# First experts' tail of a two-layer block: the next layer's weights are fetched among the experts, and TensorE sums five of eight token tiles instead of four

## The chip, the cores and the metric

One Trainium2 chip, of which the program uses one core. The metric is the time of one execution on the device, in microseconds (us); a kernel's time is the median of its runs.

## The reference

Two layers over 1,024 tokens of width 256, in 32-bit floats; every part is added onto the running sum `x`:

```python
x = x + _L0_attn_ref(_layernorm(x), ...)      # causal attention, 16 heads
x = x + _L0_ffn_ref(_layernorm(x), ...)       # 48 experts, top 8 of each token
x = x + _L1_attn_ref(_layernorm(x), ...)      # gated delta rule, 32 heads
x = x + _L1_ffn_ref(_layernorm(x), ...)       # 16 experts, top 2, and a shared one
```

The change lies at the end of the second line and in the layer norm that opens the third. There a token's result is the weighted sum of the rows that its eight experts made:

```python
y = out[flat_e, jnp.minimum(pos_c, CAP - 1)]
w = flat_w * valid.astype(flat_w.dtype)
final = jnp.zeros_like(x).at[tok].add(y * w[:, None])
```

## The kernel before, in words

The program is a row of blocks, one per stage. In each block every engine (TensorE, VectorE, ScalarE, GpSimd, SyncE) has an instruction list of its own, written by hand and gone through strictly in order; semaphores tie the lists together, and all engines meet at a block's end. The tokens stand in eight tiles of 128 (`TT` = 8, `P` = 128), a tile's row is 256 wide (`D`).

`experts0_phase` (L885 on) is the block of the first experts. GpSimd gathers token rows by index (`rows_in`, L621), TensorE turns them (L974) and multiplies them with an expert's weights (L985, L994), ScalarE and VectorE make the activation (L1109, L1049), ScalarE copies the results out (L1115), and GpSimd scatters them into a scratch tensor in DRAM (`y_dram`, "ranked_scratch" in the profile, L957), ordered by token and rank. SP's queue brings the experts' weights (`weights_in`, L616 and L617), 18 experts ahead. Among the experts ScalarE also makes diagonal matrices (`diagonals`, L1120): `diag[i][:, r, :]` has the weights of rank r of one tile on its diagonal; one set of eight per odd tile, at experts 0, 4, 8 and 12.

Then comes the tail, in which the change lies. When all scatters have landed, SP fetches for each tile the rows of ranks 0 to 3 (L945, semaphore `low[t]`) and ScalarE's queue those of ranks 4 to 7 (L1137, `high[t]`), 512 KB each, in the order of the tiles; behind them, on SP's queue, come the next layer's first weights, the call `behind(sp)` (L946), which is `DeltaWeights.first_in` (L1172 to L1175): two slabs `w`, the convolution's weights `cw`, a norm's weights `nw` and a slab `wo`.

Each tile's eight rows are summed onto `x`. VectorE takes the even tiles with eight dependent multiply-adds (its `combine`, L1070). TensorE takes the odd ones: eight matmuls of a diagonal with the rows, added up in a PSUM bank (its `combine`, L1016; each stands as two instructions in the trace), and VectorE adds the bank to `x` (`add`, L1076). Behind each pair of tiles follows the layer norm: `moments` (L1080 to L1087) on VectorE, the power -0.5 of the variance on GpSimd (L964), `normal` (L1092) on VectorE, the turning on TensorE (`norm_turn`, L1024) and a copy on ScalarE (`keep_turned`, L1140). `normal` and `norm_turn` of a pair are placed one pair later, so that GpSimd's power is covered:

```python
            for i in range(TT // 2):
                combine(2 * i)
                if i:
                    normal(i - 1)
                add(2 * i + 1)
                moments(i)
            normal(TT // 2 - 1)
```

The block after it begins with matmuls of `xn_t` with the slab `w` (L1547).

Of the kernel before, what the change touches and what calls it, by code (L numbers as in the profile page):

```python
# [9 lines left out]
ALU = mybir.AluOpType  # L10
# [3 lines left out]
P = 128  # L14
T = 1024
TT = T // P
D = 256
# [562 lines left out]
TOPK = 8  # L580
# [8 lines left out]
AHEAD = 12  # L589
EARLY = 2  # L590
QUAD = 4
QB0 = 32
NONE = 1 << 14

# [290 lines left out]
def experts0_phase(nc, x, xn, xn_t, ident, weight, gu_t, down_t, xn_dram, y_dram, buffers, cleared, behind):  # L885
# [3 lines left out]
    with ExitStack() as ctx:  # L889
        m = Memory(nc, ctx, "e0")  # L890
# [5 lines left out]
        xt_ps = [m.ps(f"xt_ps{i}", [P, 512]) for i in range(2)]  # L896
        gu_bank = [m.ps(f"gu_ps{i}", [P, 512]) for i in range(2)]
        gu_ps = [b[0:INTER, :] for b in gu_bank]
        acc_bank = m.ps("acc", [P, 512])
        y_ps = [m.ps(f"y_ps{i}", [P, 512]) for i in range(3)]  # L900
# [1 line left out]
        xt_mm, xt_c, gu_mm, silu_s, h_s, y_mm, y_c = (m.sem("xt_mm"), m.sem("xt_c"), m.sem("gu_mm"), m.sem("silu_s"),  # L902
                                                      m.sem("h_s"), m.sem("y_mm"), m.sem("y_c"))
        rows = buffers.rows
        diag = [m.sb(f"diag{i}", [P, TOPK, P]) for i in range(TT // 2)]
        stats = m.sb("stats", [P, TT, 6])
        mv = m.sb("mv", [P, TT, 2])
        var = m.sb("var", [P, TT])
# [5 lines left out]
        stats_s, mv_s, var_s, power_s, rstd_s = (m.sem("stats_s"), m.sem("mv_s"), m.sem("var_s"), m.sem("power_s"),  # L914
                                                 m.sem("rstd_s"))
        xn_s, turn_mm, turn_c = m.sem("xn_s"), m.sem("turn_mm"), m.sem("turn_c")
        acc = [b[:, 0:D] for b in (acc_bank, xt_ps[0], xt_ps[1], y_ps[2])]
        norm_ps = [gu_bank[0], gu_bank[1], y_ps[0], y_ps[1]]
        ranked = y_dram.rearrange("(t r p) d -> t p r d", r=TOPK, p=P)
        HALF = TOPK // 2  # L920
# [16 lines left out]
        @block.sync  # L937
        def _(sp):
            for e in range(EW, EK):
                sp.wait_ge(y_mm, e - EW + 2)  # L940
                buffers.weights_in(sp, e, gu_t, down_t)
            for i in range(AHEAD):
                sp.wait_ge(sent[i], 16 * NTILE // AHEAD)
            for t in range(TT):
                sp.dma_start(rows[t][:, 0:HALF, :], ranked[t][:, 0:HALF, :]).then_inc(low[t], 16)  # L945
            behind(sp)  # L946

        @block.gpsimd
        def _(pool):
# [18 lines left out]
        def _(pe):  # L968
# [36 lines left out]
                    down(e - 1)  # L1005
            down(EK - 1)

            def combine(t):
                i = t // 2
                pe.wait_ge(diag_s, i + 1)  # L1010
                for r in range(TOPK):
                    if r == 0:
                        pe.wait_ge(low[t], 16)
                    if r == HALF:
                        pe.wait_ge(high[t], 16)
                    mm = pe.matmul(acc[i], diag[i][:, r, :], rows[t][:, r, :], start=(r == 0), stop=(r == TOPK - 1),  # L1016
                                   skip_group_check=True)
                mm.then_inc(acc_mm, 1)

            def norm_turn(i):  # L1020
                pe.wait_ge(xn_s, 2 * i + 2)
                for k in range(KD):
                    for t in (2 * i, 2 * i + 1):
                        mm = pe.transpose(norm_ps[i][:, k * 2 * P + t % 2 * P:][:, 0:P], xn[:, t, k * P:(k + 1) * P], ident[:, :])  # L1024
                mm.then_inc(turn_mm, 1)

            pe.wait_ge(y_c, NTILE)
            for i in range(TT // 2):
                combine(2 * i + 1)
                if i:  # L1030
                    norm_turn(i - 1)
            norm_turn(TT // 2 - 1)

        @block.vector
        def _(dve):
# [35 lines left out]
                                             ALU.mult, ALU.add).then_inc(used, 1)  # L1071
                    done += 1

            def add(t):
                dve.wait_ge(acc_mm, t // 2 + 1)
                dve.tensor_tensor(x[:, t, :], x[:, t, :], acc[t // 2], ALU.add).then_inc(summed, 1)  # L1076

            def moments(i):
                dve.wait_ge(used, done)
                dve.bn_stats(stats[:, 2 * i, :], x[:, 2 * i, :]).then_inc(stats_s, 1)  # L1080
                dve.wait_ge(summed, i + 1)
                dve.bn_stats(stats[:, 2 * i + 1, :], x[:, 2 * i + 1, :]).then_inc(stats_s, 1)
                for t in (2 * i, 2 * i + 1):
                    dve.wait_ge(stats_s, t + 1)
                    dve.bn_aggr(mv[:, t, :], stats[:, t, :]).then_inc(mv_s, 1)
                dve.wait_ge(mv_s, 2 * i + 2)
                dve.tensor_scalar(var[:, 2 * i:2 * i + 2], mv[:, 2 * i:2 * i + 2, 1], LN_EPS, None, ALU.add).then_inc(var_s, 1)  # L1087

            def normal(i):
                dve.wait_ge(rstd_s, i + 1)  # L1090
                for t in (2 * i, 2 * i + 1):
                    dve.tensor_scalar(xn[:, t, :], x[:, t, :], mv[:, t, 0:1], rstd[:, t:t + 1],  # L1092
                                      ALU.subtract, ALU.mult).then_inc(xn_s, 1)

            for i in range(TT // 2):
                combine(2 * i)
                if i:
                    normal(i - 1)
                add(2 * i + 1)
                moments(i)  # L1100
            normal(TT // 2 - 1)

        @block.scalar
        def _(act):
# [11 lines left out]

            def diagonals(i):
                for r in range(TOPK):
                    n = (2 * i + 1) * TOPK + r
                    ins = act.activation(diag[i][:, r, :], ident[:, :], ACT.Copy, scale=weight[:, n:n + 1])  # L1120
                ins.then_inc(diag_s, 1)

            kept = 0
            for e in range(EK):
                silu(e)
                if e % 4 == 0 and e < 2 * TT:
                    diagonals(e // 4)
                while kept < NTILE and last_expert(kept) < e:
                    keep(kept)
                    kept += 1  # L1130
# [1886 lines left out]
```

## Time and profile before

| | us |
|---|---|
| three timed runs: median (lowest to highest) | 1669.9 (1666.23 to 1676.31) |
| the profiled execution, its own time | 1677.43 |
| its span, first to last instruction | 1675.6 |
| VectorE busy over the span | 1156.0 |
| TensorE busy over the span | 1406.2 |

The profile shows one execution, with every instruction's start and duration counted from the span's start. PE is TensorE, PEld its weight loads, DVE VectorE, ACT ScalarE, POOL GpSimd; SPq and ACTq are DMA issues of SyncE and ScalarE. In brackets behind a timeline row stands how long the engine was idle before it, and what ended that. An L with a number is a line of the kernel before.

### The profile page before, as it was taken

Reading aid. Unit: us, or ns where it says so; the run is one execution under the profiler, and the core shown is the slowest. Engines: PE = TensorE matmul, PEld = TensorE weight load, DVE = VectorE, ACT = ScalarE, POOL = GpSimd, SP = SyncE. Lnnn points to the kernel's source line nnn. Section 1 sums busy time; section 2 is a strip of 40 time slices with the busy share of each in tenths; the row PEclk is TensorE's granted clock in tenths of the full one; section 3 lists DMA queues with packets and bytes.
Section 4 is the critical chain, followed back from the end, with each engine's and each line's share of the span. In section 5 each row is a group of like instructions: output and inputs, shape, how many; then the busy total and the mean of one; then the engine's idle time right before and its main releaser. Section 6 shows DMA issues by size and latency. Waiting matters only on the chain. (4 is left out here: it accounts for less than half of the span.)

```text
span 1675.6 us, 38381 instructions
## 1 busy us (share of the span) xinstructions
PE 1406.2 (84%) x14345; PEld 999.1 (60%) x14345; DVE 1156.0 (69%) x2350; ACT 822.9 (49%) x2163; POOL 782.8 (47%) x1118
## 2 busy tenths in 40 slices
PE   5988994189545899999999999999999999976675
PEld 2543342066422567777777677777777777765465
DVE  6887126923475788888888788888887888833623
ACT  3334871043132466665665565665665666632122
POOL 5100000177213366467567467566566566543443
PEclk9999996589877999999999899999999999987788
DMA  8200005066723464565565464654555555331884
GB/s 280 74 2 2 2 1 157 1 199 211 256 58 66 114 148 122 149 177 125 160 156 131 128 160 122 162 153 144 139 157 148 119 160 148 99 107 57 241 253 130
DMA packets 249433, 218.72 MB, mean 131 GB/s; under 512 B 88770, under 2 KB 224962, under 8 KB 247200
## 3 DMA queue, kind: packets, MB, share of 16 engines
q1 hardware_dynamic: 234992, 192.41, 42.7%
q0 software_dynamic: 5712, 15.60, 2.8%
q10 hardware_dynamic: 8544, 8.26, 1.6%
q8 instruction: 115, 1.88, 0.5%
q14 instruction: 70, 0.57, 0.1%
HBM read 133.85 MB, written 82.25 MB: 129 GB/s over the span
## 5 line engine op out<-in xcount | busy, mean ns | idle before, releaser
L1825 DVE SCALAR_TENSOR_TENSOR d_conv<-d_big,all_cw,d_conv 128x1023 f32<-128x1023 f32 (+2 forms) x192 | 245.4, 1278 | 45.6 <-ACT d_conv L2067 43.6
L1547 PE MATMUL d_big<-all_xn_t,all_w 128*128 128x512 f32 x512 | 252.6, 624 | 18.7 <-DVE d_conv L1825 11.9
L1547 PEld LDWEIGHTS d_big<-all_xn_t,all_w 128*128 128x128 f32 x512 | 93.8, 198 | 101.4 <-issue 88.2
L2166 ACT COPY d_ys<-d_big 128x128 f32<-128x128 f32 x256 | 61.0, 266 | 177.7 <-PE d_big L1715 139.8
L2301 POOL TENSOR_TENSOR d_y<-d_y,all_xn 128x256 f32<-128x256 f32 x128 | 96.9, 757 | 107.3 <-DVE d_y L1977 89.5
L1753 PE MATMUL d_big<-all_wo,d_yt 128*128 128x256 f32 x512 | 125.5, 391 | 13.8 <-DVE d_yt L1902 13.8
L2258 POOL TENSOR_TENSOR d_vs<-d_vs,d_sv 128x1024 f32<-128x1024 f32 x32 | 61.2, 1912 | 135.6 <-DMA d_vs<-turned_v_scratch 134.3
L1686 PE MATMUL d_big<-all_w,all_xn_t 128*128 128x256 f32 x512 | 122.6, 383 | 0.0
L1753 PEld LDWEIGHTS d_big<-all_wo,d_yt 128*128 128x128 f32 x512 | 96.9, 197 | 26.3 <-issue 14.4
L1876 DVE SCALAR_TENSOR_TENSOR d_AI<-d_big,d_b_col,d_decay 128x256 f32<-128x256 f32 x256 | 104.3, 474 | 2.0 <-PE d_big L1560 1.2
L1686 PEld LDWEIGHTS d_big<-all_w,all_xn_t 128*128 128x128 f32 x512 | 93.7, 190 | 17.7 <-issue 7.2
L347 DVE TENSOR_REDUCE a_neg_max<-a_big 128x1 f32<-128x128 f32 (+7 forms) x128 | 90.3, 752 | 14.6 <-PE a_big L276 14.5
L2067 ACT ACTIVATE d_conv<-d_big,all_cw 128x1024 f32<-128x1024 f32 x64 | 71.4, 1116 | 53.4 <-PE d_big L1547 51.5
L1560 PE MATMUL d_big<-d_kq 128*128 128x256 f32 x256 | 76.9, 427 | 13.1 <-DVE d_AI L1876 12.9
L522 ACT ACTIVATE a_probs<-a_big 128x512 f32<-128x512 f32 (+3 forms) x192 | 77.0, 513 | 20.5 <-PE a_big L444 18.4
L1952 DVE SCALAR_TENSOR_TENSOR d_rv<-d_big,l_cols,d_vs 128x128 f32<-128x128 f32 x224 | 68.1, 346 | 26.6 <-PE d_big L1695 25.3
L1964 DVE SCALAR_TENSOR_TENSOR d_S<-d_S,l_gamma,d_big 128x128 f32<-128x128 f32 x192 | 57.9, 343 | 39.1 <-PE d_big L1724 38.9
L2173 ACT ACTIVATE d_junk<-d_y 128x128 f32<-128x128 f32 x256 | 79.1, 309 | 10.3 <-POOL d_y L2301 4.9
L2157 ACT ACTIVATE d_o<-d_big,l_cols 128x128 f32<-128x128 f32 x224 | 70.3, 368 | 22.4 <-ACT d_junk L2173 12.7
L1733 PE MATMUL d_big<-d_ys,d_AI 128*128 128x128 f32 x512 | 80.3, 280 | 0.0
L1715 PEld LDWEIGHTS d_big<-d_rv,d_Y 128*128 128x128 f32 x448 | 65.9, 190 | 20.2 <-DVE d_rv L1952 9.9
L2286 POOL TENSOR_TENSOR d_blk_ty<-d_blk_ty,d_blk_p 128x15 f32<-128x15 f32 (+7 forms) x240 | 68.8, 287 | 18.8
(436 smaller groups left out, 3483.2 us busy)
## 6 DMA issues: line engine op xcount, KB each, us to landing
turned_kq_scratch<-d_turned SPq DMA_DIRECT2D x32, 512.0 KB, 3.8
d_kq_tok<-turned_kq_scratch SPq DMA_DIRECT2D x128, 128.0 KB, 3.1
turned_v_scratch<-d_vs SPq DMA_DIRECT2D x16, 1024.0 KB, 4.1
d_vs<-turned_v_scratch SPq DMA_DIRECT2D x64, 256.0 KB, 5.6
grouped_y_scratch<-d_yx SPq DMA_DIRECT2D x32, 512.0 KB, 3.7
d_yx<-grouped_y_scratch SPq DMA_DIRECT2D x128, 128.0 KB, 3.1
all_w<-in_L_attn_W_qkvz SPq DMA_DIRECT2D x16, 768.0 KB
l_hold<-in_L_ffn_gate_up_proj SPq DMA_DIRECT2D x48, 192.0 KB, 3.5
```

Of the source, the lines that this page charges most:

```text
L347: dve.tensor_reduce(neg_max[:, h, q:q + 1], score_buf[(h * TT + q) % NBUF][:, :, :].rearrange("p c n -> p (c n)")[:, 0:(q + 1) * P], AX.X, ...
L522: act.activation(probs[:, n % NPB, off:512], bank[n % NST][:, off:512], ACT.Exp).then_inc(exp_done, 1)
L1547: mm = pe.matmul(big[0][:, c, :], w_sb[par][:, k, n * DK:(n + 1) * DK], xn_t[:, k, c * 512:(c + 1) * 512], start=(k == 0), stop=(k == KD - 1))
L1560: mm = pe.matmul(bank[6 + i % 2][:, (t % 2) * 256:(t % 2) * 256 + 256], kq[par][:, 0, t * P:(t + 1) * P], kq[par][:, :, t * P:(t + 1) * P] ...
L1686: mm = pe.matmul(bank[6 + i % 2][:, (t % 2) * 256:(t % 2) * 256 + 256], xn_t[:, k, t * P:(t + 1) * P], w_sb[par][:, k, 4 * DK:6 * DK], sta ...
L1733: mm = pe.matmul(bank[5][:, h * DK:(h + 1) * DK], AI[par][:, h * TT + t, 1, :], ys[:, h, :], start=True, stop=True, skip_group_check=True)
L1753: mm = pe.matmul(bank[6 + i][:, r * 256:r * 256 + 256], yt[:, (2 * i + r) * GR + h, :], wo_sb[:, h, :], start=(h == 0), stop=(h == GR - 1) ...
L1825: dve.scalar_tensor_tensor(conv[:, sh:T], src[:, 0:T - sh], cw[:, bass.ds(g, 1), COLUMN_OF[j], 3 - sh], conv[:, sh:T], ALU.mult, ALU.add). ...
L1876: ins = dve.scalar_tensor_tensor(AI[par][:, h * TT + t, :, :], bank[6 + i % 2][:, (t % 2) * 256:(t % 2) * 256 + 256].rearrange("p (a i) -> ...
L2067: act.activation(conv[:, :], big[0][:, :, :].rearrange("p c n -> p (c n)"), ACT.Copy, scale=cw[:, bass.ds(g, 1), COLUMN_OF[j], 3]).then_in ...
L2173: act.activation(junk[:, :], y[:, t, h, :], ACT.Square, accum_out=ss2[:, i:i + 1]).then_inc(s["sq2_s"], 1)
L2301: pool.tensor_tensor(part, part, zs[:, t, :], ALU.mult).then_inc(s["yg_s"], 1)
```

## The change

It has two parts. In SP's list `behind(sp)` moves ahead of the wait for the scatters and of the row transfers. And the tiles are shared out by a new tuple `BY_PE`: TensorE sums tiles 1, 3, 4, 5 and 7, VectorE 0, 2 and 6. For the fifth tile there is a fifth set of diagonals, made at expert 16, and the first accumulation bank is used a second time, once VectorE has read it (`summed`). `moments` waits for its additions ahead of its first instruction, where it waited ahead of its second. TensorE's and VectorE's lists of the tail are written out.

```diff
@@ -589,6 +589,7 @@
 AHEAD = 12
 EARLY = 2
 QUAD = 4
+BY_PE = (1, 3, 4, 5, 7)
 QB0 = 32
 NONE = 1 << 14
 
@@ -902,7 +903,7 @@
         xt_mm, xt_c, gu_mm, silu_s, h_s, y_mm, y_c = (m.sem("xt_mm"), m.sem("xt_c"), m.sem("gu_mm"), m.sem("silu_s"),
                                                       m.sem("h_s"), m.sem("y_mm"), m.sem("y_c"))
         rows = buffers.rows
-        diag = [m.sb(f"diag{i}", [P, TOPK, P]) for i in range(TT // 2)]
+        diag = [m.sb(f"diag{i}", [P, TOPK, P]) for i in range(len(BY_PE))]
         stats = m.sb("stats", [P, TT, 6])
         mv = m.sb("mv", [P, TT, 2])
         var = m.sb("var", [P, TT])
@@ -914,7 +915,7 @@
         stats_s, mv_s, var_s, power_s, rstd_s = (m.sem("stats_s"), m.sem("mv_s"), m.sem("var_s"), m.sem("power_s"),
                                                  m.sem("rstd_s"))
         xn_s, turn_mm, turn_c = m.sem("xn_s"), m.sem("turn_mm"), m.sem("turn_c")
-        acc = [b[:, 0:D] for b in (acc_bank, xt_ps[0], xt_ps[1], y_ps[2])]
+        acc = [b[:, 0:D] for b in (acc_bank, xt_ps[0], xt_ps[1], y_ps[2], acc_bank)]
         norm_ps = [gu_bank[0], gu_bank[1], y_ps[0], y_ps[1]]
         ranked = y_dram.rearrange("(t r p) d -> t p r d", r=TOPK, p=P)
         HALF = TOPK // 2
@@ -939,11 +940,11 @@
             for e in range(EW, EK):
                 sp.wait_ge(y_mm, e - EW + 2)
                 buffers.weights_in(sp, e, gu_t, down_t)
+            behind(sp)
             for i in range(AHEAD):
                 sp.wait_ge(sent[i], 16 * NTILE // AHEAD)
             for t in range(TT):
                 sp.dma_start(rows[t][:, 0:HALF, :], ranked[t][:, 0:HALF, :]).then_inc(low[t], 16)
-            behind(sp)
 
         @block.gpsimd
         def _(pool):
@@ -1005,9 +1006,11 @@
                     down(e - 1)
             down(EK - 1)
 
-            def combine(t):
-                i = t // 2
+            def combine(i):
+                t = BY_PE[i]
                 pe.wait_ge(diag_s, i + 1)
+                if i == 4:
+                    pe.wait_ge(summed, 1)
                 for r in range(TOPK):
                     if r == 0:
                         pe.wait_ge(low[t], 16)
@@ -1025,11 +1028,15 @@
                 mm.then_inc(turn_mm, 1)
 
             pe.wait_ge(y_c, NTILE)
-            for i in range(TT // 2):
-                combine(2 * i + 1)
-                if i:
-                    norm_turn(i - 1)
-            norm_turn(TT // 2 - 1)
+            combine(0)
+            combine(1)
+            norm_turn(0)
+            combine(2)
+            norm_turn(1)
+            combine(3)
+            combine(4)
+            norm_turn(2)
+            norm_turn(3)
 
         @block.vector
         def _(dve):
@@ -1071,14 +1078,15 @@
                                              ALU.mult, ALU.add).then_inc(used, 1)
                     done += 1
 
-            def add(t):
-                dve.wait_ge(acc_mm, t // 2 + 1)
-                dve.tensor_tensor(x[:, t, :], x[:, t, :], acc[t // 2], ALU.add).then_inc(summed, 1)
-
-            def moments(i):
+            def add(i):
+                t = BY_PE[i]
+                dve.wait_ge(acc_mm, i + 1)
+                dve.tensor_tensor(x[:, t, :], x[:, t, :], acc[i], ALU.add).then_inc(summed, 1)
+
+            def moments(i, added):
                 dve.wait_ge(used, done)
+                dve.wait_ge(summed, added)
                 dve.bn_stats(stats[:, 2 * i, :], x[:, 2 * i, :]).then_inc(stats_s, 1)
-                dve.wait_ge(summed, i + 1)
                 dve.bn_stats(stats[:, 2 * i + 1, :], x[:, 2 * i + 1, :]).then_inc(stats_s, 1)
                 for t in (2 * i, 2 * i + 1):
                     dve.wait_ge(stats_s, t + 1)
@@ -1092,13 +1100,22 @@
                     dve.tensor_scalar(xn[:, t, :], x[:, t, :], mv[:, t, 0:1], rstd[:, t:t + 1],
                                       ALU.subtract, ALU.mult).then_inc(xn_s, 1)
 
-            for i in range(TT // 2):
-                combine(2 * i)
-                if i:
-                    normal(i - 1)
-                add(2 * i + 1)
-                moments(i)
-            normal(TT // 2 - 1)
+            combine(0)
+            add(0)
+            moments(0, 1)
+            combine(2)
+            normal(0)
+            add(1)
+            moments(1, 2)
+            add(2)
+            normal(1)
+            combine(6)
+            add(3)
+            moments(2, 4)
+            add(4)
+            normal(2)
+            moments(3, 5)
+            normal(3)
 
         @block.scalar
         def _(act):
@@ -1116,14 +1133,14 @@
 
             def diagonals(i):
                 for r in range(TOPK):
-                    n = (2 * i + 1) * TOPK + r
+                    n = BY_PE[i] * TOPK + r
                     ins = act.activation(diag[i][:, r, :], ident[:, :], ACT.Copy, scale=weight[:, n:n + 1])
                 ins.then_inc(diag_s, 1)
 
             kept = 0
             for e in range(EK):
                 silu(e)
-                if e % 4 == 0 and e < 2 * TT:
+                if e % 4 == 0 and e < 4 * len(BY_PE):
                     diagonals(e // 4)
                 while kept < NTILE and last_expert(kept) < e:
                     keep(kept)
```

What moves, as the lists of instructions tell it. On TensorE, the tail before (e0_acc, e0_xt_ps and e0_y_ps2 are the banks of the sums, L1016; L1024 are the transposes of a normalised pair):

```order
L1016 MATMUL e0_acc<-l0_hold,e0_diag0 128x256 x8
L1016 MATMUL e0_xt_ps0<-l0_hold,e0_diag1 128x256 x8
L1024 MATMUL e0_gu_ps0<-all_ident,all_xn 128x128 x4
L1016 MATMUL e0_xt_ps1<-l0_hold,e0_diag2 128x256 x8
L1024 MATMUL e0_gu_ps1<-all_ident,all_xn 128x128 x4
L1016 MATMUL e0_y_ps2<-l0_hold,e0_diag3 128x256 x8
```

and the same place of the change:

```order
L1019 MATMUL e0_acc<-l0_hold,e0_diag0 128x256 x8
L1019 MATMUL e0_xt_ps0<-l0_hold,e0_diag1 128x256 x8
L1027 MATMUL e0_gu_ps0<-all_ident,all_xn 128x128 x4
L1019 MATMUL e0_xt_ps1<-l0_hold,e0_diag2 128x256 x8
L1027 MATMUL e0_gu_ps1<-all_ident,all_xn 128x128 x4
L1019 MATMUL e0_y_ps2<-l0_hold,e0_diag3 128x256 x8
L1019 MATMUL e0_acc<-l0_hold,e0_diag4 128x256 x8
```

The first six rows are alike, but diagonals 2 and 3 now belong to tiles 4 and 5 (before: 5 and 7), and a seventh, tile 7, stands behind them, ahead of the transposes of the third pair.

On VectorE, from the second of its own tiles on (L1077 is a tile's eight multiply-adds, L1084 the addition of a sum of TensorE, L1100 the normalisation, L1095 the variance), the change has:

```order
L1077 SCALAR_TENSOR_TENSOR all_x<-l0_hold,l0_weight,all_x 128x256 x8
L1100 TENSOR_SCALAR all_xn<-all_x,e0_mv,e0_rstd 128x256 x2
L1084 TENSOR_TENSOR all_x<-all_x,e0_xt_ps0 128x256
L1089 BN_STATS e0_stats<-all_x 128x6
L1090 BN_STATS e0_stats<-all_x 128x6
L1093 BN_AGGR e0_mv<-e0_stats 128x2 x2
L1095 TENSOR_SCALAR e0_var<-e0_mv 128x2
L1084 TENSOR_TENSOR all_x<-all_x,e0_xt_ps1 128x256
L1100 TENSOR_SCALAR all_xn<-all_x,e0_mv,e0_rstd 128x256 x2
```

Where the variance was followed by the next eight multiply-adds, there now stands the addition of tile 4 (e0_xt_ps1), and the normalisation of tiles 2 and 3 behind it.

On SP's queue, behind the last expert's weights, the change has:

```order
L1189 DMA all_w0<-in_L1_attn_W_qkvz 128x2x768
L1189 DMA all_w1<-in_L1_attn_W_qkvz 128x2x768
L1190 DMA all_cw<-in_L1_attn_conv_weight 128x16x16
L1191 DMA all_nw<-in_L1_attn_norm_weight 128x1
L1192 DMA all_wo<-in_L1_attn_W_out 128x2x256
L947 DMA l0_hold<-ranked_scratch 128x4x256 x8
```

Before, the last of these rows stood ahead of the five others.

## Rows read from the trace of the kernel before

**Rows 1.** The timeline, SP's queue, in the tail: start, duration, queue, line, transfer.

```profile
432.13 13.61 SPq L945 DMA_DIRECT2D l_hold<-ranked_scratch  x8
445.79 4.33 SPq L1172 DMA_DIRECT2D all_w<-in_L_attn_W_qkvz  x2
...
463.57 0.43 SPq L1175 DMA_DIRECT2D all_wo<-in_L_attn_W_out  x1
```

**Rows 2.** The timeline, ScalarE: the last copy of the tail.

```profile
468.78 0.58 ACT L1140 COPY all_xn_t<-e_y_ps 128x512 f32<-128x512 f32 x1 [2.82 <-PE e_y_ps L1024]
```

**Rows 3.** The timeline, TensorE's matmuls in the tail, and the next stage's first.

```profile
440.82 5.15 PE L1016 MATMUL e_acc<-l_hold,e_diag 128*128 128x256 f32 x16 [12.39 <-DMA l_hold<-ranked_scratch]
446.82 3.69 PE L1016 MATMUL e_xt_ps<-l_hold,e_diag 128*128 128x256 f32 x16 [0.85 <-DMA l_hold<-ranked_scratch]
452.33 0.66 PE L1024 MATMUL e_gu_ps<-all_ident,all_xn 128*128 128x128 f32 x4 [1.82 <-DVE all_xn L1092]
452.83 3.69 PE L1016 MATMUL e_xt_ps<-l_hold,e_diag 128*128 128x256 f32 x16
458.50 0.66 PE L1024 MATMUL e_gu_ps<-all_ident,all_xn 128*128 128x128 f32 x4 [1.98 <-DVE all_xn L1092]
459.42 4.09 PE L1016 MATMUL e_y_ps<-l_hold,e_diag 128*128 128x256 f32 x16 [0.26 <-DMA l_hold<-ranked_scratch]
...
467.63 1.11 PE L1024 MATMUL e_y_ps<-all_ident,all_xn 128*128 128x128 f32 x4 [2.30 <-DVE all_xn L1092]
474.37 2.05 PE L1547 MATMUL d_big<-all_xn_t,all_w 128*128 128x512 f32 x2 [5.62 <-PEq L40]
```

**Rows 4.** Stretches: length, each engine's busy time (instructions), granted clock, DMA share, GB/s.

```profile
405.00:410.00 5.00, 5.00 (x41) 3.67 (x40) 1.91 (x6) 1.72 (x6) 3.86 (x4) 1.00 0.31 105
440.00:442.00 2.00, 1.18 (x3) 1.03 (x4) 1.39 (x3) 0.00 (x0) 0.00 (x0) 0.50 1.10 348
446.00:466.00 20.00, 13.16 (x60) 10.06 (x60) 18.90 (x54) 1.75 (x3) 2.56 (x3) 1.00 0.99 308
466.00:468.00 2.00, 0.37 (x2) 0.37 (x3) 0.77 (x3) 0.00 (x0) 0.69 (x1) 0.92 0.00 0
```

**Rows 5.** The timeline, VectorE in the tail.

```profile
446.01 0.42 DVE L1076 TENSOR_TENSOR all_x<-all_x,e_acc 128x256 f32<-128x256 f32 x1 [4.55 <-PE e_acc L1016]
446.35 0.42 DVE L1080 BATCH_NORM_STATS2 e_stats<-all_x 128x6 f32<-128x256 f32 x1
...
447.35 0.17 DVE L1087 TENSOR_SCALAR e_var<-e_mv 128x2 f32<-128x2 f32 x1
447.43 4.20 DVE L1070 SCALAR_TENSOR_TENSOR all_x<-l_hold,l_weight,all_x 128x256 f32<-128x256 f32 x8
451.54 0.73 DVE L1092 TENSOR_SCALAR all_xn<-all_x,e_mv,e_rstd 128x256 f32<-128x256 f32 x2
452.19 0.42 DVE L1076 TENSOR_TENSOR all_x<-all_x,e_xt_ps 128x256 f32<-128x256 f32 x1
...
465.86 0.17 DVE L1087 TENSOR_SCALAR e_var<-e_mv 128x2 f32<-128x2 f32 x1
466.84 0.73 DVE L1092 TENSOR_SCALAR all_xn<-all_x,e_mv,e_rstd 128x256 f32<-128x256 f32 x2 [0.81 <-POOL e_rstd L964]
```

**Rows 6.** The timeline: the last gather (GpSimd) and its transposes (TensorE).

```profile
411.75 0.98 POOL L621 DMA_INDIRECT l_hold<-tokens_scratch,l_tok  x1 [0.30 <-issue]
...
422.37 0.44 PE L974 MATMUL e_xt_ps<-all_ident,l_hold 128*128 128x128 f32 x2
```

**Rows 7.** DMA issues: the gathers, count, median us from issue to landing.

```profile
l_hold<-tokens_scratch,l_tok POOLq DMA_INDIRECT x36, 3.8
```

**Rows 8.** The timeline, ScalarE: the activations of experts 12, 16 and 20.

```profile
365.50 0.25 ACT L1109 ACTIVATE e_act_g<-e_gu_ps 96x96 f32<-96x96 f32 x1 [0.68 <-PE e_gu_ps L985]
...
372.72 0.25 ACT L1109 ACTIVATE e_act_g<-e_gu_ps 96x96 f32<-96x96 f32 x1 [0.68 <-PE e_gu_ps L985]
...
379.68 0.25 ACT L1109 ACTIVATE e_act_g<-e_gu_ps 96x96 f32<-96x96 f32 x1 [0.67 <-PE e_gu_ps L985]
```


## Prediction

> **What bounds the kernel now.** I read the order of instructions first, then the timeline of the stretch that the change touches, engine by engine, and last the transfers. The stretch is the end of the first experts: from 432.13 us, when the gathered rows begin to be fetched [rows 1], to 469.36, when ScalarE ends its last copy (468.78 + 0.58) [rows 2]; the next stage's first matmul starts at 474.37 [rows 3]. That is 42 us of a span of 1675.6, so no part of the change can move the time by more than a few us.
>
> In that stretch VectorE sets the end. From 446.00 to 466.00 it is busy 18.90 of 20 us; TensorE 13.16 [rows 4]. Its rows show a period: eight dependent multiply-adds for an even tile (4.20 us), the normalisation of the pair before (0.73), one addition of TensorE's odd tile (0.42), moments, variance, and at once the next even tile [rows 5]. After the first even tile it idles 4.55 us for TensorE's first sum, and at the end 0.81 for GpSimd's power [rows 5]. In between VectorE waits for nobody. TensorE waits for VectorE: its transposes stand behind 1.82 and 1.98 us of idle time that the normalised tiles end [rows 3].
>
> The transfers run at full share meanwhile (1.10 and 348 GB/s at 440 us) and nothing moves from 466 to 468 [rows 4]. TensorE waits for rows only 0.85 us at 446.82 and 0.26 at 459.42 [rows 3]; VectorE, after the first tile, never.
>
> **The change, part by part.**
>
> *The next layer's loads go ahead of the rows.* Five transfers, by their shapes 2 x 768 + 128 + 0.5 + 256 KB, about 1.97 MB, stood on SP's queue from 445.79 to 464.00 [rows 1], behind the eight row transfers. Nobody waits for them: all data has arrived by 466, and the first user stands at 474.37. So taking them out gains nothing by itself. It frees DMA time for the last rows only, 1.97 MB / 348 GB/s = 5.7 us of all engines, and the last rows are met by TensorE with a wait of 0.26 us that delays nobody: VectorE reaches that sum only after its own next even tile. In their new place they are issued once SP has sent the last experts' weights, and SP then has nothing to do until 432.13. Who could suffer there are the gathers of token rows on GpSimd's queue. The last is issued at 411.75, such a gather lands in 3.8 us, and its transposes start at 422.37 [rows 6, 7]: 422.37 - 411.75 - 3.8 = 6.8 us of slack, more than the 5.7 us that the loads would take even if they went strictly first. The DMA share there is 0.31 [rows 4]. I cost this move at nothing; cover gone, it costs up to 5.7 us.
>
> First the row, then a rule: the share of 0.31 leaves two thirds of the engines free. The Trainium skill, "DMA: Bandwidth & Descriptors", section "Issuing engines are not separate DMA queues", says that transfers of SP, ScalarE and GpSimd run on the same engines and interleave; by that rule the gathers do get later, and the slack above is what decides whether it shows.
>
> *A fifth set of diagonals on ScalarE.* Eight more activations, at expert 16. Expert 12 with its diagonals to expert 16: 372.72 - 365.50 = 7.22 us; 16 to 20 without: 379.68 - 372.72 = 6.96 [rows 8]. So **+0.26 us** of the expert stage, which the fetching of rows waits for.
>
> *One tile fewer on VectorE, one more on TensorE.* VectorE loses one run of 4.20 us and gains an addition (0.34 until the next may start, 446.01 to 446.35 [rows 5]). The moments of a pair now wait for the addition before their first instruction instead of their second: 0.42 + a hand-over of 0.04 (TensorE's end at 445.97 to 446.01 [rows 3, 5]) against 0.34, so about 0.13, three times, 0.39. If VectorE never waited, that were -4.20 + 0.34 + 0.39 = about **-3.4 us**.
>
> *But both engines go strictly in order,* and TensorE's new order puts the transposes of tiles 0 and 1 ahead of tile 4. I walk it through with the distances of the old rows, in the old clock:
> - Tiles 0 and 1 as before; the variance 0.13 later, 447.48; tile 2 on VectorE 447.56; normalisation of 0 and 1 4.11 after that (447.43 to 451.54 before), 451.67; addition of tile 3, 0.65 later, 452.32, its tile being done since 446.82 + 3.69 = 450.51; variance 453.79, done 453.96.
> - TensorE idles from 450.51: the transposes start 0.79 after the normalisation (451.54 to 452.33), 452.46; tile 4 0.50 later (452.33 to 452.83), 452.96, and takes 3.69: 456.65. VectorE can add it at 456.69: **2.73 us idle**.
> - Normalisation of 2 and 3 at 457.03, tile 6 on VectorE 457.68 to 461.88. TensorE: transposes 457.82, tile 5 458.32 to 462.01, tile 7 right behind (some 3.6 us, one stream of matmuls) to 465.6. VectorE adds tile 5 at 462.05, has its variance at 463.69, and waits for tile 7 until 465.64: **1.95 us idle**.
> - Normalisation of 4 and 5 465.98; moments of 6 and 7 466.63, variance 467.63 (1.34 - 0.34 later); normalisation 0.98 after that, as 465.86 to 466.84 [rows 5], 468.61; transposes 469.40; they take 0.66 or 1.11 (at half clock, as the last ones did [rows 3]); the copy ends 470.7 to 471.1.
>
> Against 469.36 that is +1.3 to +1.8; I take +1.5, the middle. As a check: 2.73 + 1.95 + 0.17 idle, less 3.4 saved, is +1.4.
>
> **Sum:** 0 + 0.26 + 1.5 = **+1.8 us**. The profiled execution took 1677.43 us (span 1675.6), so it would take 1679.2; it lies above all three timed runs, whose median is 1669.9. Put on that: **1671.7 us**, no change that can be told. About 0.5%, 8.3 us, is what a measurement of this kernel can tell from no change; the three runs lie 10 us apart.
>
> **Rivals.**
> 1. *VectorE's load alone decides*: TensorE keeps ahead and the stage shortens by 3.4 - 0.26 = 3.2 us: **1666.7**. For it: VectorE's 18.90 of 20, and all of TensorE's five tiles and transposes would fit in the time. Against: tile 4 stands behind transposes that need VectorE's work from 451.67 on; it decides for this rival only if tile 4 ends before 453.96, and it can't start before 452.46. Chance 0.08. The Trainium skill, "Perfetto Trace Analysis", section "Identifying the Most-Contended Engine", tells one to relieve the engine with the highest occupancy first; by that rule the time would be this rival's, and the rows of the order speak against it.
> 2. *TensorE's clock falls in a new gap* (slower): the granted clock is 0.50 (1.2 GHz) at 440 us, after a long idle time, and 1.00 (2.4 GHz) from 446 to 466 [rows 4]; the first tile, partly at half clock, took 5.15 instead of 3.69, and the last transposes, after 2.30 us of idling, 1.11 instead of 0.66 [rows 3]. Behind a gap of 1.98 us the transposes still took 0.66, and the new gap before tile 4 is 452.46 - 450.51 = 1.95; that speaks against it. It decides from the point where tile 4 is summed at half clock: if the clock stays low through tiles 4, 5 and 7, each costs up to 3.7 more, 11 in all, and the transposes 0.9: **1683.6**; if it rises within each as within the first, about 3 x 1.5: 1676.2. Chance 0.05.
> 3. *The moved loads hold up the experts*: the slack of 6.8 us is an estimate from one gather; if the loads delay the gathers by more, TensorE stops once, up to 5.7 us beside the 1.8: **1677.4**. Chance 0.05.
> 4. *Nothing of it shows*: the loads were hidden, and the stall and the saving balance: 1669.9. It is not told apart from the forecast in time, only in the profile: chance 0.10.
>
> **How the numbers follow.** The forecast has 0.70, and 0.02 is left for what I don't see. The forecast and rivals 1, 3 and 4 all lie within 0.5% of 1669.9, 1661.6 to 1678.3. The range begins 1.7 below rival 1, and ends between the two values of rival 2; the runs' own spread of about 5 us to either side covers the rest: **1665 to 1679**. Slower by over 0.5%: most of rival 2, some of rival 3 and the spread, 0.06. Faster by over 0.5%: only rival 1 together with the spread, 0.04. Within: 0.90.
>
> **What the profile will show.** If right: an idle time of VectorE of about 2.7 us ahead of the addition of tile 4, put down to TensorE, and one of about 2 us ahead of that of tile 7; the last copy of the stage some 1.8 us later against its start; SP's five loads among the experts, right behind the last of their weights, no wait of TensorE on gathered tokens behind them; 7.2 us from expert 16 to 20. Wrong, if VectorE goes through without those waits, if the expert stage ends over 1 us later, or if tile 4 takes 5 us or more.

## The result, and the profile after

| | before | changed |
|---|---|---|
| median of 20 runs each, in turns on one chip | 1672.7 us | 1684.5 us (1672.1 to 1693.0) |
| ratio, 95% interval | | 1.0062 [1.0040, 1.0085] |
| profiled execution: span | 1675.6 us | 1682.6 us |
| first row transfer to ScalarE's last copy ended | 37.23 us | 40.76 us |
| first row transfer to the next stage's first matmul ("the tail" below) | 42.24 us | 46.22 us |

The change makes the kernel slower, by about 10 us (10.4 by the ratio, 11.8 between the medians); the forecast was 1671.7 us, no change. Of the 12.8 us between forecast and median, 2.8 lie in the base (three runs of the kernel before gave 1669.9, twenty 1672.7).

The timeline of the changed kernel, TensorE from the first sum on; its rows of before are [rows 3]:

```profile
442.28 6.35 PE L1019 MATMUL e_acc<-l_hold,e_diag 128*128 128x256 f32 x16 [12.32 <-DMA l_hold<-ranked_scratch]
448.47 3.62 PE L1019 MATMUL e_xt_ps<-l_hold,e_diag 128*128 128x256 f32 x16
455.18 1.11 PE L1027 MATMUL e_gu_ps<-all_ident,all_xn 128*128 128x128 f32 x4 [3.09 <-DVE all_xn L1100]
456.08 4.53 PE L1019 MATMUL e_xt_ps<-l_hold,e_diag 128*128 128x256 f32 x16
461.77 0.66 PE L1027 MATMUL e_gu_ps<-all_ident,all_xn 128*128 128x128 f32 x4 [1.16 <-DVE all_xn L1100]
462.26 3.62 PE L1019 MATMUL e_y_ps<-l_hold,e_diag 128*128 128x256 f32 x16
465.72 3.62 PE L1019 MATMUL e_acc<-l_hold,e_diag 128*128 128x256 f32 x16
...
479.87 2.04 PE L1564 MATMUL d_big<-all_xn_t,all_w 128*128 128x512 f32 x2 [6.08 <-PEq L40]
```

The order is the predicted one. The gap ahead of the first pair's transposes is 3.09 us, and behind it the transposes take 1.11 us and tile 4's sum 4.53. The stretches of two us around it (columns as in [rows 4]) show the granted clock falling:

```profile
452.00:454.00 2.00, 0.08 (x1) 0.00 (x0) 1.79 (x5) 0.00 (x0) 0.00 (x0) 1.00 1.10 347
454.00:456.00 2.00, 0.82 (x4) 0.83 (x5) 1.90 (x6) 0.00 (x0) 0.00 (x0) 0.62 1.10 348
456.00:458.00 2.00, 2.00 (x7) 1.64 (x6) 0.69 (x4) 0.59 (x1) 0.70 (x1) 0.52 1.10 349
458.00:460.00 2.00, 2.00 (x10) 1.75 (x10) 0.00 (x0) 0.00 (x0) 0.00 (x0) 1.00 0.76 240
```

The timeline, VectorE's three additions that wait, against [rows 5]:

```profile
448.67 0.42 DVE L1084 TENSOR_TENSOR all_x<-all_x,e_acc 128x256 f32<-128x256 f32 x1 [5.92 <-PE e_acc L1019]
...
460.64 0.42 DVE L1084 TENSOR_TENSOR all_x<-all_x,e_xt_ps 128x256 f32<-128x256 f32 x1 [3.92 <-PE e_xt_ps L1019]
...
469.37 0.42 DVE L1084 TENSOR_TENSOR all_x<-all_x,e_acc 128x256 f32<-128x256 f32 x1 [1.75 <-PE e_acc L1019]
```

And SP's queue, the moved loads and the rows, against [rows 1]:

```profile
401.98 0.97 SPq L1189 DMA_DIRECT2D all_w<-in_L_attn_W_qkvz  x2
402.99 0.45 SPq L1190 DMA_DIRECT2D all_cw<-in_L_attn_conv_weight  x1
403.49 9.28 SPq L1191 DMA_DIRECT2D all_nw<-in_L_attn_norm_weight  x1
412.81 0.43 SPq L1192 DMA_DIRECT2D all_wo<-in_L_attn_W_out  x1
433.65 13.80 SPq L947 DMA_DIRECT2D l_hold<-ranked_scratch  x8
```

### The profile page after: what moved, and what is told of

Its sections match the earlier page's. It is cut to its first block and busy times, and to the rows that moved or that the text cites. A ratio compares the mean times of both kernels' runs of the same rounds, so it can differ in the third digit from the quotient of the medians.

```text
span 1682.6 us, 38417 instructions
## 1 busy us (share of the span) xinstructions
PE 1413.5 (84%) x14361; PEld 1005.8 (60%) x14361; DVE 1159.0 (69%) x2343; ACT 825.8 (49%) x2171; POOL 783.9 (47%) x1118
## 3 DMA queue, kind: packets, MB, share of 16 engines
q10 hardware_dynamic: 8544, 8.26, 1.6%
## 5 line engine op out<-in xcount | busy, mean ns | idle before, releaser
L1703 PEld LDWEIGHTS d_big<-all_w,all_xn_t 128*128 128x128 f32 x512 | 94.3, 192 | 21.3 <-issue 10.4
L347 DVE TENSOR_REDUCE a_neg_max<-a_big 128x1 f32<-128x128 f32 (+7 forms) x128 | 90.5, 752 | 13.0 <-PE a_big L276 12.8
L1577 PE MATMUL d_big<-d_kq 128*128 128x256 f32 x256 | 79.1, 437 | 12.8 <-DVE d_AI L1893 12.8
```

Source lines behind the costliest of these rows:

```text
L347: dve.tensor_reduce(neg_max[:, h, q:q + 1], score_buf[(h * TT + q) % NBUF][:, :, :].rearrange("p c n -> p (c n)")[:, 0:(q + 1) * P], AX.X, ...
L1577: mm = pe.matmul(bank[6 + i % 2][:, (t % 2) * 256:(t % 2) * 256 + 256], kq[par][:, 0, t * P:(t + 1) * P], kq[par][:, :, t * P:(t + 1) * P] ...
L1703: mm = pe.matmul(bank[6 + i % 2][:, (t % 2) * 256:(t % 2) * 256 + 256], xn_t[:, k, t * P:(t + 1) * P], w_sb[par][:, k, 4 * DK:6 * DK], sta ...
```

## The experiments

In the table, "wait 4" is VectorE's idle time ahead of adding tile 4, "first sum" TensorE's time for tile 1. Each ratio is to the kernel before, run in turns with it; the kernels that share such a measurement on one chip are a job. Tail and waits are of one profiled execution each.

| kernel | first sum | wait 4 | tail | ratio [95%] |
|---|---|---|---|---|
| before | 5.15 | none | 42.24 | |
| changed | 6.35 | 3.92 | 46.22 | 1.0062 [1.0040, 1.0085] |
| changed, second job | 6.75 | 4.12 | 46.86 | 1.0052 [1.0020, 1.0084] |
| loads only | 6.56 | none | 43.43 | 1.0012 [0.9985, 1.0039] |
| sums only | 6.67 | 4.08 | 46.82 | 1.0040 [1.0015, 1.0065] |
| sums first | 6.19 | none | 41.75 | 0.9995 [0.9965, 1.0024] |
| tile 4 first | 5.13 | none | 41.89 | 1.0007 [0.9980, 1.0034] |
| kept busy | 6.22 | 2.60 | 44.71 | 1.0079 [1.0051, 1.0106] |
| kept busy, second job | 5.14 | 3.00 | 43.97 | 1.0066 [1.0041, 1.0090] |
| before + delay of 12 | 5.32 | none | 46.03 | 1.0018 [0.9995, 1.0040] |
| before + delay of 24 | 5.24 | none | 50.00 | 1.0063 [1.0034, 1.0091] |
| before + drain | 5.16 | none | 39.27 | 0.9989 [0.9959, 1.0019] |
| changed + drain | 6.21 | 5.53 | 44.63 | 1.0005 [0.9978, 1.0031] |
| sums first + drain | 6.31 | none | 38.18 | 1.0019 [0.9991, 1.0047] |
| tile 4 first + drain | 6.18 | none | 39.19 | 0.9991 [0.9963, 1.0019] |
| kept busy + drain | 6.74 | 2.60 | 41.97 | 1.0050 [1.0024, 1.0075] |

**Which part costs: the loads or the sums?** *Loads only* is the kernel before with one line moved; *sums only* is the changed kernel with it moved back.

```diff
+            behind(sp)
             for i in range(AHEAD):
                 sp.wait_ge(sent[i], 16 * NTILE // AHEAD)
...
-            behind(sp)
```

> The kernel before with one part of the change alone: the five loads of the next layer's weights go ahead of the row transfers; sums and their order stay as before. Theory 1 (the order of the sums is at fault: VectorE waits for TensorE, and TensorE's clock falls while it waits for VectorE): nothing of the 10 us; ratio to before 0.998 to 1.002, the tail (first row transfer to ScalarE's last copy) 36.5 to 37.5 us as in the kernel before (37.2). Theory 2 (the moved loads are at fault, in the experts or in what comes later): most of the 10 us, ratio 1.004 or more.

> The change without the move of the loads: five tiles on TensorE, the loads behind the row transfers as before. Theory 1: all of the slowdown, ratio 1.004 to 1.008, a tail of 39 to 41 us with VectorE idle 3 to 4 us ahead of the addition of tile 4. Theory 2: ratio 1.002 or less.

> The changed kernel once more, beside the others. Both theories: ratio 1.004 to 1.009. A second profile shows whether the gap ahead of the first pair's transposes (3.09 us in the first profile, half clock behind it) comes again: theory 1 says a tail of 39 to 41.5 us again, and no more than 1 us of difference in the stages ahead of it and behind it; if the tail is 39 us or less and the time is still 10 us longer, the loss lies outside of the tail.

The loads cost at most 0.39%, and nothing that their intervals can tell; the expert stage is not longer with them (from its first transposes to the first row transfer 92.8 us in the changed kernel, 92.7 in loads only, 93.3 before). The sums cost 0.4% alone. So the tail's new order is where to look. In time the two add up to what the whole change costs, 0.12% + 0.40% against 0.52% in the same job, but with intervals of 0.25 to 0.3% to either side that agreement is partly luck.

The tail of loads only was expected as before, and came 1.19 us longer: its first sum was a long one (6.56 us). So it shows the old order behind a long first sum. The timeline of loads only, TensorE, the first pair's transposes and the sum behind them:

```profile
456.30 1.11 PE L1024 MATMUL e_gu_ps<-all_ident,all_xn 128*128 128x128 f32 x4 [2.89 <-DVE all_xn L1092]
457.21 4.72 PE L1016 MATMUL e_xt_ps<-l_hold,e_diag 128*128 128x256 f32 x16
```

The gap and the slow sum are there without the change. In the old order that sum is tile 5's, which VectorE adds only behind its own next tile, and VectorE did not wait. In the order of the change VectorE waits for it. Against this tail of 43.43 us, those of the changed kernel and of sums only are 2.8 and 3.4 us longer, not 4.0 and 4.6.

**The order or the number of sums?** *Sums first* keeps five sums on TensorE and puts tiles 4, 5 and 7 ahead of transposes that wait; *tile 4 first* moves tile 4 alone.

```diff
 # sums first
             combine(1)
-            norm_turn(0)
             combine(2)
-            norm_turn(1)
+            norm_turn(0)
             combine(3)
+            norm_turn(1)
             combine(4)
 # tile 4 first
             combine(1)
-            norm_turn(0)
             combine(2)
+            norm_turn(0)
             norm_turn(1)
```

> The change with TensorE's order altered: tile 4 is summed ahead of the transposes of tiles 0 and 1, tile 5 ahead of those of 2 and 3, tile 7 ahead of those of 4 and 5. Theory 1: VectorE no longer waits ahead of the addition of tile 4, the tail shrinks to 35.5 to 37 us, and the ratio is 0.997 to 1.001. Theory 2: the loads still cost their part, ratio 1.004 or more.

> The changed kernel, with TensorE's sum of tile 4 alone put ahead of the first pair's transposes; tiles 5 and 7 stay where the change has them, behind the second pair's transposes. Theory, the wait before tile 4 is nearly the whole loss and the one before tile 7 is set by the landing of tile 7's rows: VectorE doesn't wait before tile 4, waits 0.8 to 2 us before tile 7, and the next stage's first matmul comes 41.5 to 43.0 us after the first row transfer (46.2 to 46.9 in the changed kernel, 42.2 before), the time within 0.15% of the kernel before. Rival, both waits count: tile 7's sum comes behind tile 5's and the next stage comes 43.5 to 45 us after the first row transfer, the time 0.15 to 0.4% longer than before.

Both take the loss away, and tile 4 alone does it: tail 41.75 and 41.89 us, ratios that hold 1. (In one job the medians are 1687.2 us for the changed kernel and 1673.1 for sums first.) The same work on the same engines costs 4.3 to 5.1 us less of tail in another order. The timeline of sums first, TensorE, shows tiles 3 and 4 as one stream and what ends the gain:

```profile
447.89 7.13 PE L1019 MATMUL e_xt_ps<-l_hold,e_diag 128*128 128x256 f32 x32
454.86 0.60 PE L1027 MATMUL e_gu_ps<-all_ident,all_xn 128*128 128x128 f32 x4
455.30 3.62 PE L1019 MATMUL e_y_ps<-l_hold,e_diag 128*128 128x256 f32 x16
458.75 0.60 PE L1027 MATMUL e_gu_ps<-all_ident,all_xn 128*128 128x128 f32 x4
460.55 3.69 PE L1019 MATMUL e_acc<-l_hold,e_diag 128*128 128x256 f32 x16 [1.20 <-DMA l_hold<-ranked_scratch]
```

The last sum waits 1.20 us for the rows of tile 7. So the tail is 0.5 us shorter than before, where VectorE's load alone (rival 1) would give 3.2: with VectorE relieved, the landing of the last rows sets the end.

**How much of the wait is the clock?** *Kept busy* is the changed kernel with six matmuls into unread columns in the gap.

```diff
             combine(1)
+            for r in range(6):
+                pe.matmul(xt_ps[1][:, D:2 * D], diag[1][:, r, :], rows[3][:, r, :],
+                          start=True, stop=True, skip_group_check=True)
             norm_turn(0)
```

> The changed kernel, with six further matmuls of 128x256 into unread columns of a bank, put on TensorE between the sum of tile 3 and the first pair's transposes, where it idled 3.09 us in the changed kernel's profile. At 0.46 us each (3.69 us for 8) they fill 2.8 us of it. Theory, order and clock together: the granted clock stays at 1.0, the transposes take 0.60 to 0.66 us instead of 1.11 and tile 4's sum 3.6 to 3.7 us instead of 4.5 to 4.7, so that VectorE's wait before it adds tile 4 falls from 3.9-4.1 us to 2.6-2.9 us (what the order alone costs), and the next stage's first matmul comes 1.0 to 1.5 us earlier than in the changed kernel, 45.0 to 45.6 us after the first row transfer. Rival, order alone: the clock has no part, the wait stays at 3.9 to 4.1 us and the next stage 46.2 to 46.9 us behind the first row transfer. Rival, clock alone: the wait falls under 1.5 us and the next stage comes under 44 us behind it. By time the theory gives about 1.5 us less than the changed kernel, less than the interval of one comparison.

The timeline of kept busy, TensorE:

```profile
451.19 2.75 PE L1034 MATMUL e_xt_ps<-l_hold,e_diag 128*128 128x256 f32 x12
454.41 0.66 PE L1027 MATMUL e_gu_ps<-all_ident,all_xn 128*128 128x128 f32 x4 [0.46 <-DVE all_xn L1103]
454.90 3.62 PE L1019 MATMUL e_xt_ps<-l_hold,e_diag 128*128 128x256 f32 x16
```

and VectorE's addition of tile 4:

```profile
458.56 0.42 DVE L1087 TENSOR_TENSOR all_x<-all_x,e_xt_ps 128x256 f32<-128x256 f32 x1 [2.60 <-PE e_xt_ps L1019]
```

In the trace the theory holds: transposes 0.66, tile 4 3.62, wait 4 2.60 us where the prediction walked to 2.73. The order costs 2.6 us of the 3.9 to 4.1, the clock the other 1.3 to 1.5 (2.9 in changed + drain below, whose wait is 5.53). In time it does not hold: 13 us more than before, though the tail is only 2.5 longer. Kept busy was measured again, and with the drain that comes further down:

> The version with TensorE kept busy in the gap, once more: its next stage started 44.7 us after the first row transfer, 2.5 us later than in the kernel before, but its time was 13 us longer (ratio 1.0051 to 1.0106), while a plain delay of 3.8 us cost 3 us. Theory, that was the scatter of single executions: the ratio comes out at 1.001 to 1.004. Rival, the order of the change costs something in the next stage besides the later start: 1.005 or more again.

> The changed kernel with TensorE kept busy in the gap and with the drain on GpSimd. Theory, what the parts give back adds up: the next stage starts 41.2 to 41.8 us after the first row transfer, 0.5 to 1 us earlier than in the kernel before, and the ratio is 0.999 to 1.001. Rival, the order of the change costs something in the next stage besides the start: 1.003 or more.

Both rivals came true: 0.66% and 0.50%, with tails of +1.7 and -0.3 us. (In the second job the first sum was short, the gap too, and the added matmuls ran past it and held up the transposes: 3.00 us.) These kernels lose 9 to 11 us outside the tail. Part of it shows: in all three profiles GpSimd's second solve of the next stage starts behind an idle time of 7.7 us that the profile puts down to nothing, 5.4 to 5.6 in the thirteen others. The timeline of kept busy + drain, then of changed + drain:

```profile
592.09 0.61 POOL L2299 TENSOR_TENSOR d_blk_ty<-l_eye_block 128x256 f32<-128x256 f32 x1 [7.68 <-issue]
```

```profile
590.69 0.61 POOL L2296 TENSOR_TENSOR d_blk_ty<-l_eye_block 128x256 f32<-128x256 f32 x1 [5.46 <-issue]
```

Why six more matmuls over 100 us earlier do that was not found. One thing differs in the traces: in the three, a transfer of 16 KB on a queue that brings instructions (q8) starts within that idle time, 4.8 us ahead of the solve; in the thirteen others none starts in the 10 us ahead of it. That a longer instruction list moves such transfers to places where they are waited for is a rival that no run tested, and 2.2 us are not 9 to 11. So kept busy separates the clock from the order in the tail's trace, but not by its time.

**Does the time follow the start of the next stage?** The changed kernel lost 9 to 10 us, its tail 4.0 to 4.6. A delay that touches no order: 12 or 24 further statistics on VectorE ahead of the last pair's moments.

```diff
+                if i == TT // 2 - 1:
+                    for k in range(12):
+                        dve.bn_stats(unread[:, k, :], x[:, 2 * i, :])
                 dve.bn_stats(stats[:, 2 * i, :], x[:, 2 * i, :]).then_inc(stats_s, 1)
```

> The kernel before, with 12 further statistics of 128x256 on VectorE, written to an unread buffer, ahead of the last pair's moments: at 0.34 us from start to start 4.1 us, so that the last transposes, GpSimd's last power, its drain and the next stage come 4.1 us later, about as late as in the changed kernel (46.3 us after the first row transfer), and nothing else changes. Theory, the time follows the start of the next stage: 4 to 6 us longer than before, a ratio of 1.0025 to 1.0035. Rival, a later start upsets the next stage as well, which would explain why the changed kernel lost 9 to 10 us by its medians where its last stretch before the next stage is 4 to 4.6 us longer: 8 to 11 us longer, a ratio of 1.005 to 1.0065.

> The same with 24 statistics, 8.2 us. Theory, the time follows the start of the next stage: 8 to 10 us longer than before, a ratio of 1.005 to 1.006, and twice what 12 statistics cost. Rival, a later start upsets the next stage as well: 12 us or more, or a loss that is no more than with 12 statistics, since it came from the upset and not from the lateness.

Tails of +3.79 and +7.76 us cost 3.0 us [-0.8, 6.7] and 10.5 [5.7, 15.2]: a delay costs about what it is long, within wide intervals. That the lateness itself upsets the next stage is ruled out for 12 statistics, where it was to cost 8 us or more, and not for 24, whose interval holds both answers.

**What holds the end of the tail?** The next stage starts 5.01 us behind ScalarE's last copy before, 5.46 in the changed kernel, but in both 8.26 us behind the start of GpSimd's last power (466.11 and 471.61), with an idle time of 7.52 us on GpSimd that ends in the barrier at which all engines meet. The timeline of before and then of changed, GpSimd's last power and its first instruction of the next stage:

```profile
466.11 0.69 POOL L964 TENSOR_TENSOR e_rstd<-e_var,e_power 128x2 f32<-128x2 f32 x1 [5.30 <-DVE e_var L1087]
474.33 0.20 POOL L2216 MEMSET d_rv<- 128x128 f32 x1 [7.52 <-POOLq L40]
```

```profile
471.61 0.70 POOL L965 TENSOR_TENSOR e_rstd<-e_var,e_power 128x2 f32<-128x2 f32 x1 [3.21 <-DVE e_var L1095]
479.83 0.20 POOL L2233 MEMSET d_rv<- 128x128 f32 x1 [7.52 <-POOLq L40]
```

The trace's records have a drain there, an instruction of GpSimd that takes 6.54 us. *The drain kernels* add one behind the last scatter, where GpSimd only waits for VectorE.

```diff
+            pool.drain()
             pool.memset(power[:, :], -0.5).then_inc(power_s, 1)
```

> The kernel before, with one added drain on GpSimd behind its last scatter, ahead of its powers, at a time when it would only wait for rows. In every profile so far GpSimd's drain at the end of this stage takes 6.5 us after its last power, and the next stage starts about 1.7 us behind it, 5.0 us after ScalarE's last copy in the kernel before. Theory, the drain clears what the stage's scatters and gathers left on GpSimd and has to be paid once: the added one takes some 6 us hidden under the row transfers, the last one under 1.5 us, and the next stage starts 1.5 to 2.5 us behind ScalarE's last copy instead of 5.0, so 39 to 40 us after the first row transfer instead of 42.2; the time is 2 to 4 us shorter (ratio 0.9975 to 0.999). Rival, the drain belongs to the power operations or to the end of the stage whatever came before: 6.5 us again at the end and no change, or up to 0.2 us longer.

> The version with tiles 4, 5 and 7 summed ahead of the transposes (sums_first, whose time was 0.9995 of the kernel before), with the same added drain on GpSimd. If the drain has to be paid once, the next stage starts 38.5 to 39.5 us after the first row transfer instead of 41.75 and the time is 2 to 4 us under the kernel before (ratio 0.997 to 0.999). If not, 41.75 us again and a ratio of 0.9995.

> The changed kernel with one drain on GpSimd behind its last scatter, as in the kernel before with a drain (where the next stage started 1.78 us behind ScalarE's last copy instead of 5.0). Theory, the time follows the start of the next stage: the drain gives back 3.2 to 3.7 us, the next stage starts 42.5 to 43.5 us after the first row transfer, and the time is 0.1 to 0.35% longer than before. Rival, what the changed order costs lies elsewhere in part: the start comes as early, but the time stays 0.45% or more longer than before.

> The version with tile 4's sum alone ahead of the transposes (whose time was 1.0007 of the kernel before), with the drain on GpSimd: the next stage starts 38 to 39.5 us after the first row transfer instead of 41.9, and the time is 0.1 to 0.3% under the kernel before. If the time doesn't follow the start of the next stage, the ratio stays at 1.000.

The timeline of before + drain, GpSimd:

```profile
430.40 0.98 POOL L957 DMA_INDIRECT ranked_scratch<-e_ye,l_place  x1 [0.31 <-issue]
437.24 0.10 POOL L961 MEMSET e_power<- 128x8 f32 x1 [5.86 <-issue]
...
467.60 0.69 POOL L965 TENSOR_TENSOR e_rstd<-e_var,e_power 128x2 f32<-128x2 f32 x1 [6.11 <-DVE e_var L1088]
472.14 0.20 POOL L2217 MEMSET d_rv<- 128x128 f32 x1 [3.85 <-POOLq L40]
```

The added drain takes 6.99 us in the records, hidden; the one at the end then takes 0.80. In all five drain kernels the next stage starts 1.77 to 1.79 us behind ScalarE's last copy instead of 4.99 or more. That takes 2.7 to 3.6 us off the tail in four pairs (2.0 against the second profile of kept busy) and 1.6 to 2.2 in the changed kernel. In time it shows in one place only: changed + drain, 1.0005, has its interval below that of the changed kernel's first job, though not of its second. Its tail is 44.63 us, not the expected 42.5 to 43.5, since there tile 4's sum took 6.14 us, at a granted clock of 0.50 up to 459 us. No version can be told from the kernel before as faster. Sums first + drain is a miss: its tail is 4.1 us shorter than before, which would be a ratio of 0.9976, and its interval begins at 0.9991. So one us of time for one of tail, which the delays bear out, does not hold for every version.

## Why the prediction was wrong, by its steps

**The moved loads at nothing:** right, as far as loads only can tell (at most 0.39%). Rival 3 is out: no wait, no longer expert stage.

**The fifth diagonals, +0.26 us:** right where they stand: from expert 16 to 20 the changed kernel took 7.23 us (373.98 to 381.21 on ScalarE) against 6.96. In the length of the expert stage it is not told apart; that spread from 92.7 to 93.6 us whatever the kernel.

**The walk through the two orders: right in kind, short in size.** VectorE was to wait 2.73 us for tile 4 and 1.95 for tile 7; it waited 3.92 and 1.75. ScalarE's last copy was to come 1.5 us later against the first row transfer; it came 3.5 later.

**The first step that failed is the sentence against rival 2: "the new gap before tile 4 is 452.46 - 450.51 = 1.95; that speaks against it".** Two things went into it from [rows 3] that held for that profile and not for this one. There the first sum took 5.15 us, and tile 3 then waited 0.85 for its rows, so that it ended 4.50 us after VectorE's addition of tile 1 began (450.51 - 446.01). In the changed profile the first sum took 6.35 us, the rows of tile 3 were there by then, and tile 3 ended 448.47 + 3.62 = 452.09, 3.42 after that addition (448.67). TensorE was done 1.08 earlier by VectorE's clock, and the gap grew to 3.09. Across it the granted clock fell, as rival 2 said, and rose again within tile 4's sum: +0.45 in the transposes and +0.84 in tile 4. The rival's price for three such sums was too high, since tiles 5 and 7 ran at full clock: 1.3 us came of the 11.9 in its dearer case. That its 1683.6 lies next to the measured 1684.5 is luck. Its chance of 0.05 was far too low, since its condition came in all four profiles of this order with the gap left empty.

The first sum is short in 6 of the 16 profiles (5.13 to 5.32 us) and long in 10 (6.18 to 6.75). Both come in the old order and in the new ones, but short ones in four of five profiles of the old order and in two of eleven of the others; whether the change has a part in that, so few can't tell. Nor was 1.98 us a safe gap. Ahead of the last transposes, a gap of 1.97 or 1.98 us was followed by 0.66 us of transposes in the changed kernel, by 1.12 in sums first and 1.11 in kept busy. A margin of a fraction of a us, read from one execution, was taken as fixed.

**The second step that failed is "so no part of the change can move the time by more than a few us".** The tail's own 4.0 us, put on 1672.7, give 1676.7, which lies inside the stated range. What took the time out of it are some 6 us that the tail does not hold, and that the prediction put at nothing. Where they arise stays open, and even that they belong to the order is not settled: sums only need not have them (below), and changed + drain, in the same order, took 0.8 us more than before with a tail 2.4 longer.

**Rival 1, VectorE's load alone:** sums first nearly makes this rival's condition true (VectorE waits for no tile 4, and 0.87 us for tile 7), and in the tail its gain of 3.2 us did not come. The time can't tell: the interval of 0.9965 to 1.0024 holds 1 and also the 0.998 of such a gain. The Trainium skill, "Perfetto Trace Analysis", section "Identifying the Most-Contended Engine", says to optimize the engine with the highest occupancy first; by that rule this version should have gained. The trace differs: the tail's end moved to the landing of tile 7's rows, 0.5 us under before.

**The end of the tail:** the prediction took ScalarE's last copy for it. It was GpSimd's drain behind its last power, which VectorE's last variance sets off. This changed the sum little, since both move with VectorE.

**What is explained, and what is not.** VectorE's waits of 3.92 + 1.75, less the 3.4 saved, are 2.3 us; the first sum, 1.2 longer in this profile, brings it to 3.5 of the 3.98 by which GpSimd's last power, and with it the next stage, comes later against the first row transfer; 0.5 I don't follow up. At one us of time for one of tail, that leaves 6 us of the first job's 10.4 [6.7, 14.2] and 4 of the second's 8.7 [3.3, 14.1] (its tail is +4.6). For sums only, 6.7 us [2.5, 10.9] against 4.6 of tail, nothing need be left. Some of it may be clock. The next stage has stretches at low clock, in other places in each profile. Ten us of the kernel before, and another ten and those same times of the changed kernel:

```profile
935.00:945.00 10.00, 9.48 (x70) 7.34 (x71) 8.81 (x15) 2.31 (x6) 3.82 (x2) 0.51 0.21 60
```

```profile
580.00:590.00 10.00, 9.26 (x46) 7.50 (x47) 6.22 (x17) 3.10 (x7) 0.93 (x2) 0.66 0.00 0
...
935.00:945.00 10.00, 9.71 (x172) 6.53 (x172) 8.61 (x10) 7.48 (x15) 3.67 (x3) 1.00 0.85 216
```

In most sets of runs of one kernel the longer runs have a lower mean granted clock: among the 35 of the kernel before in the job of loads only, 1.3 us for each 0.001 (correlation -0.70; over all sets -0.15 to -0.93). And the changed kernel's mean is lower, 0.919 over its 20 and over its 12 runs, where the kernel before had 0.922 or 0.923 in every job. At that slope 0.003 goes with some 4 us (an estimate). It is no proof: before + delay of 24, which only waits longer, has 0.920, so a low mean can follow from waiting as well. That the change makes low stretches more frequent, and that they are what is left, is not shown.

## What to carry to other kernels

When work moves from the busiest engine to an idler one, the order on the second engine decides: put ahead what depends on transfers alone, and behind it what waits for the first engine; here one sum moved ahead of four transposes took away the whole loss that can be told. A gap on TensorE is priced with the clock that follows it, and a gap worked out from one execution can be a us longer in the next. Before believing an end of a stage, look for the engine whose idle time ends in the barrier.

## What the runs showed of the hardware that was not expected

This stage, in which GpSimd issues 36 scatters and most of 36 gathers, ends in a drain of 6.54 us on GpSimd, though 36 us lie between the last scatter and that drain; a drain given earlier took 6.99 us and left 0.80 at the end. What of the transfers it clears was not tried apart. The first sum behind TensorE's 12 us of idling took either 5.1 to 5.3 or 6.2 to 6.75 us, by when the granted clock rose within it: in the kernel before (440.82, 5.15 us) it is 0.50 up to 443 us and 1.00 from 444 on, in the changed kernel (442.28, 6.35 us) 0.50 up to 447 and 1.00 from 448 on.
